# The ternary group scaling of a perceiver layer moves from GpSimd to VectorE

## What was changed

GpSimd's 64 multiplications by the group scales go. VectorE makes the same multiplication right after its rounding, and its end is what TensorE's transposes wait for. The semaphore between VectorE and GpSimd goes, and so does VectorE's wait for the scaling of an earlier chunk, which kept the two scale buffers apart.

```diff
-            def scale_ternary(c, u):
-                pool.wait_ge(tern_ratio, c + 1)
-                part = wb[c % 3][:, :].rearrange("p (g w) -> p g w", g=GR)
-                nc.gpsimd.tensor_tensor(part, part, gscale[u][:, :].unsqueeze(2).to_broadcast([P, GR, GROUP]),
-                                        ALU.mult).then_inc(tern_ready, 1)
...
                 dve.wait_ge(wb_ready, c + 1)
                 w = wb[c % 3][:, :].rearrange("p (g w) -> p g w", g=GR)
-                wait_if(dve, tern_ready, c - 1)
...
                 link(nc.vector.tensor_scalar(w, w, 1.0, -1.0, ALU.min, ALU.max))
-                nc.vector.tensor_scalar(w, w, ROUND, ROUND, ALU.add, ALU.subtract).then_inc(tern_ratio, 1)
+                link(nc.vector.tensor_scalar(w, w, ROUND, ROUND, ALU.add, ALU.subtract))
+                nc.vector.tensor_tensor(w, w, gscale[u][:, :].unsqueeze(2).to_broadcast([P, GR, GROUP]),
+                                        ALU.mult).then_inc(tern_ready, 1)
```

More of the change, by code:

```diff
@@ L247, in perceiver_layer @@
         z_full, z_added = sem("z_full"), sem("z_added")
-        wb_ready, tern_ratio, tern_ready = sem("wb_ready"), sem("tern_ratio"), sem("tern_ready")
+        wb_ready, tern_ready = sem("wb_ready"), sem("tern_ready")
         h_relu, hq_ready, h_high, h_low = sem("h_relu"), sem("hq_ready"), sem("h_high"), sem("h_low")
@@ L357, in _ @@
                 split_low(wt[b % 2], wnat, b + (4 * NB + 2))
-                if b > 2:
-                    scale_ternary(b - 3, (b + 1) % 2)
             pool.wait_ge(bias_wide_in, 16)
@@ L366, in _ @@
             for b in range(4, NB):
-                scale_ternary(NB + b - 5, (b + 1) % 2)
                 split_out(b)
@@ L370, in _ @@
                     add_bias(3)
-            scale_ternary(READY - 3, 1)
-            scale_ternary(READY - 2, 0)
             pool.wait_ge(w_split, 2 * NB + 1)
             normalise(2, xd)
-            scale_ternary(READY - 1, 1)
             pool.wait_ge(x_hi, 4 + 3 * 2 * TT)
@@ L381, in _ @@
                     accumulate_square(c - 1)
-                made = made_in(c)
-                if made is not None and made < CHUNKS:
-                    scale_ternary(made, made % 2)
         @block.tensor
```

## The program it belongs to

```python
x = x + xattn(layernorm(x), ctx, Wq, Wkv, Wout)      # causal softmax, 16 heads of 64
x = x + attn(layernorm(x), w_qkv, b_qkv, w_fc, b_fc) # one key and value head, causal
x = x + ffn(layernorm(x), W_fc, W_proj)

def _ternary_weight(w, group_size):                  # group_size 64
    wb = w.astype(jnp.bfloat16)
    wg = wb.reshape(-1, group_size)
    scale = jnp.clip(jnp.mean(jnp.abs(wg), axis=-1, keepdims=True), 1e-08, None)
    q = jnp.clip(jnp.round(wg / scale), -1.0, 1.0)
    qs = (q * scale).reshape(w.shape).astype(w.dtype)
    return w + jax.lax.stop_gradient(qs - w)

def ffn(x, W_fc, W_proj):                            # W_fc 4096x1024, W_proj 1024x4096
    h = jnp.square(jax.nn.relu(jnp.einsum('bsd,hd->bsh', x, _ternary_weight(W_fc, 64))))
    hn = rms_norm(h)
    return jnp.einsum('bsh,dh->bsd', hn, _ternary_weight(W_proj, 64))
```

## Baseline

| | before |
|---|---|
| median of 3 runs | 1059.72 us (1058.77 to 1060.11) |
| profiled execution, its own time | 1060.13 us |
| its span in the trace | 1058.3 us |
| PE busy | 1024.2 us (97%) |
| DVE busy | 651.6 us (62%) |
| ACT busy | 468.5 us (44%) |
| POOL busy | 298.6 us (28%) |
| POOL L349, the scaling | 64 of 1914 ns, 122.5 us |
| DVE L1401, the multiply by the inverse scales | 64 of 1225 ns, 78.4 us |

### One profiled run, no edit

One profiled execution on the slowest core, in us unless ns is written; L12 is line 12 of the kernel. 1 busy time (PEld: TensorE's weight loads), 2 busy tenths in 40 slices (PEclk: granted clock), 3 DMA queues, 4 the chain that ended last, 5 costly groups with the idle time before them and its releaser, 6 DMA issues.

```text
span 1058.3 us, 20669 instructions
## 1 busy us (share of the span) xinstructions
PE 1024.2 (97%) x8796; PEld 809.7 (77%) x8796; DVE 651.6 (62%) x1022; ACT 468.5 (44%) x792; POOL 298.6 (28%) x153
## 2 busy tenths in 40 slices
PE   5799999999999999999999999999999999999998
PEld 4688888899998877789998444444445999999987
DVE  5534444454325499775966979889977765464601
ACT  3333434430014334432223677777799444434320
POOL 2100000000032123237533455655655422222200
PEclk9899999999999999999999999999999999999999
DMA  7011101016104423146325332333443644655521
GB/s 250 9 55 37 32 31 50 21 50 199 53 20 180 142 79 100 51 121 210 101 80 215 124 126 97 126 105 114 130 129 100 219 131 141 208 160 175 175 99 51
DMA packets 70521, 119.02 MB, mean 112 GB/s; under 512 B 5472, under 2 KB 42336, under 8 KB 70176
## 3 DMA queue, kind: packets, MB, share of 16 engines
q1 hardware_dynamic: 70432, 117.72, 33.9%
HBM read 88.08 MB, written 29.36 MB: 111 GB/s over the span
## 4 chain that ended last, share of the span: by engine, by line
PE 85%; DVE 10%; ACT 2%; issue 1%; DMA 1%; POOL 1%; SPq 0%; DVEq 0%; ACTq 0%; POOLq 0%
PE pj L766 21%; PE pj L726 19%; PE pj L420 18%; PE pj L586 16%; PE tr L398 7%; PE sc L497 1%; PE sc L474 1%; PE sc L407 1%; DVE xt_lo L1261 1%; DVE wb L1401 1%; DMA ctxnat<-in_ctx 1%; DVE gsum L1398 1%; DVE wb L1403 1%; DVE sm L1318 1%; DVE sm L1327 1%
## 5 line engine op out<-in xcount | busy, mean ns | idle before, releaser
L766 PE MATMUL pj<-ternP,hsplit 128*128 128x256 bf16 x2048 | 228.1, 273 | 0.0
L766 PEld LDWEIGHTS pj<-ternP,hsplit 128*128 128x128 f16 x2048 | 199.3, 98 | 22.8
L586 PE MATMUL pj<-wpair,ot_hi 128*128 128x256 f32 x1024 | 188.2, 285 | 1.6 <-DVE xd L1449 1.5
L349 POOL TENSOR_TENSOR wb<-wb,gscale 128x1024 bf16<-128x1024 bf16 x64 | 122.5, 1914 | 238.2 <-DVE wb L1403 238.2
L586 PEld LDWEIGHTS pj<-wpair,ot_hi 128*128 128x128 f32 x1024 | 159.2, 192 | 2.7 <-DVE xd L1449 1.7
L420 PE MATMUL pj<-xt_hi,wpair 128*128 128x512 f32 x512 | 157.1, 408 | 1.9 <-DVE xt_lo L1261 1.9
L726 PE MATMUL pj<-xf_hi,ternP 128*128 128x512 f16 x512 | 154.5, 381 | 0.0
L726 PE MATMUL pj<-xf_lo,ternP 128*128 128x512 f16 x512 | 154.5, 381 | 0.0
L586 PE MATMUL pj<-wpair,ot_lo 128*128 128x256 f32 x512 | 144.8, 283 | 0.0
L1101 ACT ACTIVATE turned<-tr,up 128x128 bf16<-128x128 bf16 x256 | 69.6, 383 | 105.4 <-PE tr L398 105.4
L420 PEld LDWEIGHTS pj<-xt_hi,wpair 128*128 128x128 f32 x512 | 92.4, 191 | 20.2 <-issue 2.1
(11 more groups left out here) (131 smaller groups left out, 1349.4 us busy)
## 6 DMA issues: line engine op xcount, KB each, us to landing
wf<-in_L_ffn_W_fc SPq DMA_DIRECT2D x32, 512.0 KB, 3.7
ternary_kept<-turned SPq DMA_DIRECT2D x64, 256.0 KB, 2.1
ternP<-ternary_kept SPq DMA_DIRECT2D x64, 256.0 KB, 2.8
wf<-in_L_ffn_W_proj SPq DMA_DIRECT2D x32, 512.0 KB, 4.6
xs<-in_x SPq DMA_DIRECT2D x2, 2048.0 KB, 13.7
wnat<-in_L_xattn_Wq SPq DMA_DIRECT2D x8, 512.0 KB, 3.3
wnat<-in_L_xattn_Wout SPq DMA_DIRECT2D x8, 512.0 KB, 3.4
xs<-in_x SPq DMA_DIRECT2D x4, 1024.0 KB, 10.8
```

The source lines that it names most:

```text
L349: nc.gpsimd.tensor_tensor(part, part, gscale[u][:, :].unsqueeze(2).to_broadcast([P, GR, GROUP]), ALU.mult).then_inc(tern_ready, 1)
L586: last = nc.tensor.matmul(part, ot[op][:, k, i * P:(i + 1) * P], wpair[pair % 2][:, :, wp, k, :], start=(k == 0 and op == wp and i % 2 == ...
L766: last = nc.tensor.matmul(pj[s][n][:, (i % 2) * WIDE:(i % 2 + 1) * WIDE], hsplit[:, blk, part, i * P:(i + 1) * P], ternP[c // 2 % 2][:, :, ...
```

## Measured

Change in run time: +0.17%.

The kernel is slightly slower. Over 20 runs of each, before took 1058.32 us in the median (1056.24 to 1060.40) and after 1059.86 us (1058.71 to 1061.13): a ratio of 1.0017, with a 95% interval of 1.0010 to 1.0024, or +1.5 us. The 1059.72 us quoted ahead was the median of three of those runs of before. The profiled execution of after took 1059.53 us, its span 1057.7 us. The traced execution of before lies 1.8 us over the median of its kernel and that of after 0.3 us under, so in the two traces after is the shorter by 0.6 us: the traces serve here for the stages, the runs for the total.

What follows compares the result with a forecast made beforehand. From 360 us on TensorE was taken to bound the kernel, with 7.2 us of listed waits for VectorE and GpSimd. The terms -1.5 - 1 + 2 summed to -0.5 us, giving 1059.2 us, range 1055.5 to 1063.5 us.

Steps and rivals of the forecast that it cites:

- I charge 2 us there: First rounds of self-attention, where VectorE has no slack: 1.23 us more per round lengthens the wait for pT, charged at 2 us.
- partly absorbed by stalls that end when GpSimd's low part ends: First rounds of self-attention: part of VectorE's added 1.23 us per round disappears into existing stalls, leaving a 2 us charge.
- if nothing is absorbed in four rounds: Strongest slower case, self-attention: 4 x 1.23 us less one removed stall of 1.5 us costs 3.4 us, about 1063.1 us; slower 0.29.
- The price of the multiplication: On VectorE, per chunk: the added multiplication takes as long as its twin by the inverse scales, 1.23 us.
- The chunks reached TensorE earlier: Transposes waiting for a scaled chunk get it 0.7 us earlier in two places, plus some remaining wait: about 1.5 us saved.
- The wait in the output projection: Output projection: the 1.5 us wait shrinks by perhaps 1 us, as GpSimd's low part no longer queues behind a scaling pass.
- The stall of about 1.5 us beside a scaling: Each GpSimd scaling pass was estimated to cost the VectorE instruction beside it about 1.5 us where one follows at once.
- keep VectorE's load per chunk about the same: Feed-forward block: the added 1.23 us multiplication is offset by the removed stall of about 1.5 us per pass.

## Looking back

### Why the prediction was half right

The measured time lies within the forecast range and within 0.2% of before, but on the other side of it: a gain of 0.5 us was forecast, and the change costs 1.5 us (1059.86 against 1058.32 us). That it lies only 0.7 us from the forecast of 1059.2 us is in part luck: the forecast started from a time of before that was 1.4 us too long, and in the two traces the loss in self-attention is 3.4 us larger than was charged and the gain behind it 1.9 us larger than was counted, so that the errors cancel in part.

**The main cause.** Seven rounds of self-attention make a chunk each. In the first four VectorE had no time to spare, in the last three too little, and the added multiplication made it the engine that sets the round: the second and the third grew from 15.2 to 16.5 us. In the trace, TensorE's waits for VectorE's copy of the transposed attention weights (pT) rose from 2.8 to 7.6 us and the stretch from the first chunk to the output projection grew from 127.4 to 132.8 us. With the scaling of these seven chunks alone on VectorE the kernel took 1062.82 us against 1058.02 us of before, run beside it; with these seven alone left on GpSimd it took 1054.41 us. So the change consists of a loss of about 5 us there and a gain of about 4 us behind it.

**Why there is no time to spare.** GpSimd's low-part pass of 2.4 us (the weight less its rounded part, L323) runs in each of these rounds. In the first four it held up a VectorE instruction before the change and after it: after it the rounding took 2.65 us where it takes 0.43 us alone. One round of VectorE is then 2.2 us of stall and 14.3 us of the rest (16.5 - 2.2), against the 15.3 us that a round lasts where TensorE sets it; before the change it was 2.2 and 13.0 us, 15.2 us in all, which just fitted. In the last three rounds the pass fell into idle time of VectorE before the change and held nothing. After it the idle time was gone, and the pass held an instruction in each of them too, which took 2.35, 3.38 and 2.61 us instead of 0.17, 1.23 and 0.43 us. With seven eighths of the low part left out in these seven rounds the kernel after the change took 1049.66 us, its round 15.3 us and its wait for pT 0.3 us; the kernel before with the same part left out took 1053.35 us, so that the move then gains 3.7 us instead of costing 1.5 us. The multiplication alone fits; the multiplication and the stall together do not.

**The step that failed: "I charge 2 us there".** The prediction charged 2 us for the added 1.23 us a round in the first rounds of self-attention. The term was mis-sized: the stretch grew by 5.4 us. The added time was to be "partly absorbed by stalls that end when GpSimd's low part ends", as if that pass stood at a fixed time. It does not: in the kernel after it waits for ScalarE's part of the same round and starts 16.5 us after the last one, where it was 15.3 us before, so it moves with the round. The stall did not shrink: the rounding took 2.64, 2.65 and 2.65 us in the second, third and fourth round. The prediction's way to a slower time, "if nothing is absorbed in four rounds", 3.4 us, was what happened in those four: at their end the masking, counted from the first chunk, began 3.7 us later than before. For the last three rounds nothing was charged. VectorE of the kernel before waited 6.1 us for TensorE in them (3.3, 2.3 and 0.5 us), but that idle time also hid GpSimd's pass; once it was used up the stalls came back, and the rest of the 5.4 us, 1.7 us, arose there.

**The steps that held.** The price of the multiplication was right (1.23 us forecast, 1.26 us in the mean). The chunks reached TensorE earlier: that wait fell from 2.9 to 1.3 us, by 1.6 us where 1.5 us was forecast. The wait in the output projection fell by 0.6 us, where 1 us was forecast. The reason given for it, that GpSimd's low part no longer queues behind a scaling, is seen in the traces: before, two instructions of 0.17 us took 1.68 and 2.32 us beside the scaling and the low part behind it; after, the low part ran ahead of them, right behind the bias addition, and held one multiplication, 3.09 instead of 1.23 us. So 3.7 us of stall became 1.9 us, and the new multiplication added 1.2 us: 0.6 us less.

The stall of about 1.5 us beside a scaling is there where a VectorE instruction follows at once (1.61 instead of 0.17 us in the rows of before). That it would keep VectorE's load per chunk about the same in the feed-forward block held in part. The subtraction of the high part (hsplit) fell there from 1.98 to 1.42 us in the mean, but other instructions met GpSimd's remaining passes instead: from 565 to 815 us the 25 new multiplications take 30.7 us, and VectorE's busy time rose from 217.2 to 226.9 us, by 0.4 us a chunk. Over the whole kernel it rose by 0.9 us a chunk (59.2 us for 64). In the feed-forward block this cost nothing: TensorE has no new wait there.

**A gain that was not forecast.** Behind the first addition of the output projection the traces give 4.4 us, where 1.5 + 1 = 2.5 us were forecast. Of this 2.2 us are the two waits, 0.5 us was not traced, and 1.7 us is TensorE's clock: matched one by one, its matmuls stand 1.7 us closer together from 590 to 595 us. In the trace of before the clock fell to half for some matmuls after the wait of 2.0 us for GpSimd's scaled chunk. This is the timeline of PE there, and the same stretch in a window (us, busy time of PE, PEld, DVE, ACT and POOL, granted clock, DMA share, GB/s), both of the kernel before:

```profile
589.84 0.62 PE L398 MATMUL tr<-identb,wb 128*128 128x128 bf16 x8 [1.98 <-POOL wb L349]
590.29 0.59 PE L726 MATMUL pj<-xf_hi,ternP 128*128 128x512 f16 x2
...
592.00 1.06 PE L726 MATMUL pj<-xf_lo,ternP 128*128 128x512 f16 x2
```

```profile
570.00:600.00 30.00, 27.35 (x149) 15.70 (x148) 27.80 (x52) 17.07 (x26) 12.75 (x8) 0.94 0.62 238
```

The kernel after in the same window:

```profile
570.00:600.00 30.00, 28.41 (x173) 18.26 (x172) 26.83 (x54) 18.25 (x28) 8.29 (x6) 1.00 0.66 255
```

A pair of matmuls took 1.06 us instead of 0.59 us, a granted clock of 0.94 in the mean of 30 us against 1.00: for a moment the engine ran at the lower of its levels, 1.2 instead of 2.4 GHz. The dip came back with GpSimd scaling the later chunks (granted clock 0.94) and stayed away in the kernels where VectorE scales them, whose wait there is 1.3 us. But it also stayed away once, in the kernel before with seven eighths of the low part left out, with the same wait of 2.0 us; the stretch took 564.8 us there, 2.8 us more than after the change. And over repeated runs the granted clock of a whole execution is no different, 0.993 in the mean of 10 runs of before and of 20 runs of after, while the two traces have 0.992 and 0.995. So the shorter wait is not shown to be the cause, and how much of the 1.7 us belongs to the change is open. It bears on the size of the gain, not on the place of the loss: the dip lies behind self-attention.

### What to carry to other kernels

Before moving work onto an engine that is 62% busy overall, find the stage where it has no idle time, and price the work there in full: one such stage of 130 us undid what the other 560 us gained. A stall is no slack to hide new work in if the instruction that causes it is started by the same loop, because it moves with the loop; and idle time that hides such a stall is less than it looks, because new work uses up the idle time and brings the stall with it. When work goes from GpSimd to VectorE chunk by chunk, it can also be moved for some chunks only: here, leaving seven of 64 where they were turned a loss of 1.5 us into a gain of 3.6 us.

### What the runs showed of the hardware

GpSimd and VectorE held each other up for whole instructions in these traces, small ones as long as large ones. An instruction on 128x16 elements, 0.17 us alone, took 2.35 us beside a low-part pass; the new multiplication, 1.23 us alone, took 3.38 us in one round where it began 0.08 us after the pass (2.37 us). It works the other way too: GpSimd's pass over 128x128 took 0.47 us, and 1.49 us when it began 0.05 us after VectorE's multiplication. The masking, which reads PSUM and one SBUF tile, was not held: its 32 instructions took 0.68 to 0.69 us each, in the kernel before and after, beside GpSimd's passes or not. Nor were the reductions of a chunk, 64 of 1.21 to 1.22 us.

The Trainium skill, "SBUF — State Buffer", section "SBUF: two separate sides", says that the two engines share one pair of ports as an exclusive lock, taken by whoever starts first for the whole instruction, and that on VectorE it concerns fast two-port modes and instructions with two SBUF inputs. The traces agree: the rounding (0.43 us for the 1,024 columns for which the multiplication takes 1.23 us) and the multiplications were held, the reductions and the PSUM readers not. That a multiplication moved to VectorE holds up GpSimd in its turn (1.49 instead of 0.47 us) is the same rule from the other side.
